# Two-layer decoder with routed experts: a down product ahead of the transposes of x, and the value product behind the first piece of each slot

**Profiler page.** How to read it: one execution, slowest core, us unless ns; L and a number is a source line. 1 busy time by engine, 2 the same in 40 slices (tenths; PEclk the granted TensorE clock), 3 DMA queues, 4 the chain that set the end, 5 groups by cost and what they waited for, 6 DMA issues and landing times. The chain is left out here.

```text
span 1233.7 us, 20736 instructions
## 1 busy us (share of the span) xinstructions
PE 1144.5 (93%) x7260; PEld 832.7 (67%) x7260; DVE 631.2 (51%) x2164; ACT 489.1 (40%) x1233; POOL 194.2 (16%) x261
## 2 busy tenths in 40 slices
PE   7999999999999999988999999996887999999986
PEld 6777877777777777665656655564555676667765
DVE  3255757565656656555411211124667777777641
ACT  4354535354545445323222222220344444454531
POOL 0101121211212112220100000004222222221000
PEclk9999999999999999999899999999788999999999
DMA  6101002020202020054311111112111333133222
GB/s 218 66 12 60 27 27 77 27 78 27 77 18 78 27 92 22 11 181 144 124 46 46 43 43 48 48 39 64 45 45 57 93 107 118 48 100 101 79 90 90
DMA packets 56055, 84.58 MB, mean 69 GB/s; under 512 B 9619, under 2 KB 38675, under 8 KB 54803
## 3 DMA queue, kind: packets, MB, share of 16 engines
q1 hardware_dynamic: 52882, 74.87, 18.6%
q0 software_dynamic: 3072, 8.39, 2.1%
HBM read 62.69 MB, written 20.55 MB: 67 GB/s over the span
## 5 line engine op out<-in xcount | busy, mean ns | idle before, releaser
L1071 PE MATMUL bank<-s_w,s_tT 128*128 x312 | 140.5, 593 | 0.6 <-ACT s_tT L975 0.6
L1002 ACT ACTIVATE s_w<-bank,s_mcol 128x256 f32<-128x256 f32 x256 | 97.0, 489 | 77.9 <-PE bank L1071 77.6
L1961 DVE CUSTOM_DVE_ANT_0 s_w<-bank,s_ki 128x256 f32<-128x256 f32 x256 | 90.6, 419 | 13.8 <-PE bank L1071 13.7
L1071 PEld LDWEIGHTS bank<-s_w,s_tT 128*128 128x128 f32 x312 | 56.2, 190 | 56.7 <-issue 56.7
L1071 PE MATMUL bank<-s_xT,s_wq 128*128 128x256 f32 x336 | 86.6, 401 | 3.4 <-ACT s_xT L860 2.3
L842 ACT ACTIVATE s_probs<-bank,s_nmax 128x256 f32<-128x256 f32 x128 | 59.5, 471 | 74.2 <-DVE s_nmax L1786 74.2
L1786 DVE TENSOR_REDUCE s_nmax<-bank 128x2 f32<-128x512 f32 x64 | 44.0, 687 | 61.1 <-PE bank L1071 61.0
L1071 PEld LDWEIGHTS bank<-s_xT,s_wq 128*128 128x128 f32 x336 | 64.3, 202 | 15.4 <-issue 4.0
L1071 PE MATMUL bank<-s_probsT,s_V 128*128 128x256 f32 x256 | 69.1, 393 | 2.9 <-ACT s_probsT L908 1.4
L1071 PE MATMUL bank<-s_KT,s_QT 128*128 128x256 f32 x256 | 66.6, 384 | 1.1 <-ACT s_probs L842 1.1
L1834 DVE TENSOR_REDUCE s_nmp_e<-bank 128x2 f32<-128x512 f32 x64 | 39.8, 685 | 43.3 <-PE bank L1071 43.3
(11 more groups left out here) (293 smaller groups left out, 2313.5 us busy)
## 6 DMA issues: line engine op xcount, KB each, us to landing
s_w<-in_w SPq DMA_DIRECT2D x24, 512.0 KB, 5.5
s_x<-rows_by_expert SPq DMA_DIRECT2D x39, 128.0 KB, 2.0
expert_out<-s_nT SPq DMA_DIRECT2D x39, 128.0 KB, 1.7
s_QT<-in_W SPq DMA_DIRECT2D x16, 256.0 KB, 3.4
s_OT<-in_W SPq DMA_DIRECT2D x4, 1024.0 KB, 6.1
s_w<-in_W SPq DMA_DIRECT2D x16, 256.0 KB, 3.2
s_w<-in_W SPq DMA_DIRECT2D x4, 1024.0 KB, 5.9
s_cT<-in_cT SPq DMA_DIRECT2D x14, 256.0 KB, 3.2
```

The costliest lines, as they stand in the source:

```text
L1002: ins = a.activation(ring1[4 * (Q % 2) + g][:, t, :], hs_ps[g][:, t, :], ACT.Exp, bias=mcol[:, c, t:t + 1])
L1071: return pe.matmul(o, l, rh, start=(k == 0), stop=(k == n - 1))
L1961: ins = v.tensor_tensor_reduce(junk[g][:, t, :], hs_ps[g][:, t, :], mask1[:], -1.0, BIG, ALU.add, ALU.min, nmp[Q % 2][:, t, 32 * g + spare ...
```

**Starting point.**

| | before |
|---|---|
| median of 3 runs | 1238.27 us (1234.82 to 1238.38) |
| profiled execution, own time / span | 1235.51 us / 1233.7 us |
| TensorE matmul busy | 1144.5 us (93%), 7260 instructions |
| VectorE busy | 631.2 us (51%) |
| ScalarE busy | 489.1 us (40%) |
| GpSimd busy | 194.2 us (16%) |
| stretch 1050 to 1100 us: TensorE / VectorE / ScalarE busy | 47.10 / 38.36 / 23.92 us |
| the same stretch: granted TensorE clock | 0.97 |
| TensorE waits for the normalised x in 850 to 1234 us | 16.7 us in 9 waits |
| TensorE waits for ScalarE's exponentials there | 4.5 us in 6 waits |
| TensorE waits for VectorE's maxima there | 2.6 + 2.2 us in 10 waits |

**Reference program.**

```python
ah = tanh(a)                                   # x3 -> scan over the tokens -> projection
y  = scan(ah, b * x);  x = layernorm(x + y @ w_out.T + b_out)
q  = (x @ Wq + bq), k = (ctx @ Wk + bk), v = (ctx @ Wv + bv)      # 16 heads of 16
x  = layernorm(x + softmax(where(mask == 0, -1e20, q k^T) / 4) v @ Wo + bo)
e  = argmax(mean(x, tokens) @ Wr + br)         # one expert of 8 for a whole sequence
x  = layernorm(x + relu(x @ W1[e] + c1[e]) @ W2[e] + c2[e])
```

**Patch.** The second half of the first down product moves ahead of x3's transposes where both exist (bodies 3 to 6). The query half Q1H moves ahead of them too in bodies 0 to 2. In every slot the value product of Q-2 moves from behind the scores to behind the transposed scores of Q-1. The last sequence's final norm and its store are done in two halves of 128 tokens.

```diff
-                for c, i in ((b + 1, X3T), (b - 2, ROUTE), (b, Q1H), (b - 3, DOWN(b - 3, 1)),
+                for c, i in ((b, Q1H) if b < 3 else (B, Q1H), (b + 1, X3T), (b - 2, ROUTE),
+                             (b, Q1H) if b >= 3 else (B, Q1H), (b - 3, DOWN(b - 3, 1)),
...
             def store_c(c):
+                if c == B - 1:
+                    for t in range(T2):
+                        sp.wait_ge(f_out, c + 1 + t)
+                        sp.dma_start(out[c, t * P:(t + 1) * P, :], xF[c % 2][:, t, :]).then_inc(out_done, 16)
+                    return
...
             for b in BODIES:                       # ScalarE
+                if has(b) and b < 3:
+                    if b > 0:
+                        HC.W.out(a, NQ * b - 1, TURN)
+                    masked_half(b, Q1H, 1, qq, (bqe, bqo), (evens, odds))
                 if has(b + 1):
                     FC.full(a, b + 1, X3T)
...
-                if has(b):
+                if has(b) and b >= 3:
                     masked_half(b, Q1H, 1, qq, (bqe, bqo), (evens, odds))
...
                     score(HC, Q, raised)           # TensorE, window
+                before()
+                if 0 <= Q < 8:
+                    if Q > 0:
+                        HC.W.out(pe, Q - 1, TURN)
+                    awake_in(WC, Q, TURN, 4)
+                if quad(Q - 1):
+                    scoreT(HC, Q - 1, tops)
                 if quad(Q - 2):
...
                     weighted(HC, Q - 2)
-                before()
-                if 0 <= Q < 8:
-                    if Q > 0:
-                        HC.W.out(pe, Q - 1, TURN)
-                    awake_in(WC, Q, TURN, 4)
-                if quad(Q - 1):
-                    scoreT(HC, Q - 1, tops)
                 if quad(Q):
                     turn_max(HC, Q)
                 after()

                 def a0():
+                    if has(b - 3) and has(b + 1):
+                        ffn_down(b - 3, 0, 1)
+                    if has(b) and b < 3:
+                        halfT(b, Q1H, 1, wq1, x4T)
                     if has(b + 1):
                         pe.wait_ge(x3_ok, b + 2)
                         turn(FC, b + 1, X3T, x3)
...
-                    if has(b - 3):
+                    if has(b - 3) and not has(b + 1):
                         ffn_down(b - 3, 0, 1)

                 def b0():
-                    if has(b):
+                    if has(b) and b >= 3:
                         halfT(b, Q1H, 1, wq1, x4T)
...
+            def last_norm(t):                      # VectorE
+                c, n = B - 1, nF
+                src, dst = rF[c % 2][:, t, :], xF[c % 2][:, t, :]
+                FC.out(v, c, DOWN(c, t))
...
+                v.bn_stats(n.st[:, t, :], src).then_inc(n.stats, 1)
...
+                v.bn_aggr(n.mv[:, t, :], n.st[:, t, :]).then_inc(n.mean, 1)
...
+                v.tensor_scalar(n.ve[:, t:t + 1], n.mv[:, t, 1:2], EPS, None, ALU.add).then_inc(n.var, 1)
+                v.wait_ge(n.root, c + t + 1)
+                v.tensor_scalar(dst, src, n.mv[:, t, 0:1], n.rstd[:, t:t + 1], ALU.subtract, ALU.mult).then_inc(f_out, 1)
```

More of the change, by code:

```diff
@@ L702, in _ @@
                     mask_load(b + 2)
-            sp.wait_ge(out_done, 16 * B)
+            sp.wait_ge(out_done, 16 * (B + 1))
         @block.gpsimd
@@ L731, in _, with root_of @@
             g.wait_ge(len_ok, 1)
+            def root_of(n, k, t):
+                g.wait_ge(n.var, k)
+                g.tensor_tensor(n.rstd[:, t:t + 1], n.ve[:, t:t + 1], half[:, t:t + 1], ALU.pow).then_inc(n.root, 1)
             def root(n, k):
@@ L816, in _ @@
                     root(nC, 2 * (b + 1) + 2)
-                if has(b - 3):
+                if has(b - 3) and b - 3 < B - 1:
                     root(nF, b - 2)
+                if b - 3 == B - 1:
+                    for t in range(T2):
+                        root_of(nF, b - 2 + t, t)
                 if has(b - 2):
@@ L1987, in add_ps @@
                 FC.out(v, c, i)
+            def last_norm(t):
+                c, n = B - 1, nF
+                src, dst = rF[c % 2][:, t, :], xF[c % 2][:, t, :]
+                FC.out(v, c, DOWN(c, t))
+                if t == 0:
+                    v.wait_ge(out_done, 16 * (c - 1))
+                v.bn_stats(n.st[:, t, :], src).then_inc(n.stats, 1)
+                v.wait_ge(n.stats, c + t + 1)
+                apart(v)
+                v.bn_aggr(n.mv[:, t, :], n.st[:, t, :]).then_inc(n.mean, 1)
+                v.wait_ge(n.mean, c + t + 1)
+                v.tensor_scalar(n.ve[:, t:t + 1], n.mv[:, t, 1:2], EPS, None, ALU.add).then_inc(n.var, 1)
+                v.wait_ge(n.root, c + t + 1)
+                v.tensor_scalar(dst, src, n.mv[:, t, 0:1], n.rstd[:, t:t + 1], ALU.subtract, ALU.mult).then_inc(f_out, 1)
             def heads_after(Q):
@@ L2013, in _ @@
                     down_out(b - 3, 0)
+                if b - 3 == B - 1:
+                    last_norm(0)
                 heads_after(4 * b)
@@ L2031, in _ @@
                     stats(nC, 2 * (b + 1) + 1, 2 * (b + 1) + 1, r)
-                if has(b - 3):
+                if b - 3 == B - 1:
+                    last_norm(1)
+                if has(b - 3) and b - 3 < B - 1:
                     FC.out(v, b - 3, DOWN(b - 3, 1))
```

**Forecast.** The prediction took TensorE to bound the second layer's full slots. Its terms, 13 us lost in slots (18 less 5), minus 4 for the down product and 2.5 at the end, gave about 6.5 us slower: 1245 us, 8 in 10 between 1229 and 1257.

**After the run.** Change in run time: +1.8%.

The changed kernel takes 1261.9 us (median of 3 runs, 1258.09 to 1263.45) against 1238.27 us: ratio 1.0182, 95% interval [1.0156, 1.0207], slower by 23.6 us. The profiled execution took 1258.09 us with a span of 1256.4 us.

A forecast was written before the change was run, and what follows sets the result against it.

The forecast's parts named there:

- TensorE is the bound in full slots: Second layer's full slots: TensorE sets the time, as transposed scores' second half waits for VectorE's last maximum.
- The value product costs 0.8 to 1.07 us a slot: Full slots: behind the transposed scores it fills no wait and delays the turn of the maxima by 0.8 to 1.07 us.
- Some 20 slots, 18 us in all: Value product's cost over some 20 full slots: 18 us, before perhaps 5 us given back.
- Earlier exponentials give back 5 us: Full slots: earlier exponentials shorten waits at the next scores, giving back perhaps 5 us and leaving 13 us lost.
- The moved down product gives back 4 us in four bodies: Wait for x's normalised rows: slow down product gone, 1.5 us a body at full clock, some 4 us over four bodies.
- the condition in the forecast: Four bodies with the moved down product: nothing gained if the lower clock falls on the next products.
- The end gives 2.5 us: Last norm by halves saves part of norm, statistics and store; with emptier last slots some 2.5 us.
- The other side at 1227 us: Clock stays up after the filled gap, maxima end early enough in most slots: 1227 us; chance of faster 0.28.

**Why the prediction was wrong.**

The direction was right, and so was the cost of a full slot; the forecast of 1245 us (1229 to 1257) was too low by 17 us. The main cause of the slowdown is the value product behind the transposed scores. Put back ahead of the first piece, with all else of the change kept, the kernel took 1237.3 us instead of 1261.9; moved alone in the kernel before, it cost 2.4% (1269.3 us against 1239.7); put behind the first piece but still ahead of the transposed scores, 1231.8 us. TensorE meets the wait for VectorE's last maximum earlier, is released no sooner, and has the 1.07 us of the value product still to do before it turns the maxima, which VectorE waits for.

In the profiled executions the kernel lost 22.7 us: 14.4 in bodies 0 to 2 and 12.6 in bodies 3 to 7, less 3.2 at the end and 1.1 ahead of the slots. Point by point:

- **TensorE is the bound in full slots.** Not in all of them. In the third slot of body 5 VectorE works without idle time from the turn of one slot's maxima to the last maximum of the next, 7.77 us before the change and after it. The value product now lies between that maximum and the next turn, so the slot grew from 9.38 to 10.38 us.
- **The value product costs 0.8 to 1.07 us a slot.** Right. The 16 slots of bodies 3 to 7 that are not at the gap lost 1.00 us each against the kernel before, and with only the value product put back they were 0.85 us shorter than in the changed kernel.
- **Some 20 slots, 18 us in all.** This is the step that failed. The count left out bodies 0 to 2, so they were priced at nothing, and they lost another 14.4 us (105.3 to 119.7 us): 6.3 us of idle time of TensorE and 8.0 us of longer busy time. In slots with an empty first piece TensorE stood up to 2.1 us for the maxima, and the granted clock between 905 and 960 us was 0.73 where it had been 0.88. Products behind such a wait ran at 1.2 instead of 2.4 GHz: a value product of 1.93 us instead of 1.07, an output projection of 3.39 instead of 1.89. The value product moved alone gives this stretch 120.8 us, so no other part of the change is needed for it. Dummy transposes laid into the waits of four of these slots brought the clock between 905 and 960 us to 0.84 and the stretch to 111.2 us. One thing stays open: with the value product put back directly behind the scores and the query half still ahead of the transposes, the stretch took 115.4 us in the profiled execution, and 109.5 us with the value product between the first piece and the transposed scores.
- **Earlier exponentials give back 5 us.** Missed. The waits did go: TensorE's named waits for the exponentials fell from 4.5 to 0.6 us over the layer, and the busy time of the scores in bodies 3 to 7 fell from 28.3 to 23.2 us, mainly in each body's first slot (in body 5 from 1.77 to 1.16 us). Yet the 16 other slots lost 1.00 us each, all of the value product. In the third slot of body 5 there was no such wait to remove, as the scores took 1.16 us before and after; whether the first slots gained by it is not shown.
- **The moved down product gives back 4 us in four bodies.** Right as a net, 3.45 us, and partly by luck, as two larger terms met. In the first slots of bodies 3 to 6 the down product's move is worth 10.0 to 11.2 us (61.75 to 51.73 us with the value product moved too, 55.18 to 44.03 without), and the value product's place costs 6.6 to 7.7. That it leaves the same gap is right: the wait for x3 in body 5 was 1.57 us instead of 1.88. But the gap was not what cost the time. With the value product between the first piece and the transposed scores, 0.97 us of that wait stayed in body 5, and the four slots took 44.13 us; with none left, 44.03. What was gained is the slow down product of 3.54 us, which had run 2.6 us past the last maximum of the slot. In the changed kernel the low clock moved to the next products, as the condition in the forecast had it (a value product of 1.94 us in body 5).
- **The end gives 2.5 us.** It gave 3.16. Only about half a microsecond is the halved norm and store: with the value product moved alone the end is already 2.66 us shorter (55.52 against 58.18).
- **The other side at 1227 us.** Its terms do not add up to that: four times 2 us, 5 us for the exponentials and 2.5 us for the end, taken from 1238.3 us, make 1222.8.

The Trainium skill, "TensorE: Matmul & The Clock Gate", section "HAM oscillation — how this bites in real kernels", tells of a kernel in which waits between groups of matmuls threw TensorE back to the lower clock, so that each next group started cold. This trace agrees but for the start: the first 8 products behind the 1.97 us wait at 926 us still ran at full speed (1.13 us), those behind them at half speed, and with dummies in that wait all ran at full speed.

**What to carry to other kernels.**

Work whose inputs are ready belongs ahead of the wait that ends last in a slot, not behind it. Follow the chain that leads to that wait, here VectorE's 7.77 us from the turn to the last maximum, and keep work out from between its end and what starts it again. Before a reorder, add up what each engine has to do before it meets the wait: here 3.1 us of scores and first piece (1.16 + 1.97) against a last maximum that ended 4.4 us after the scores began. A gap need not be closed: it was enough to move the slow product out from behind it. Count slots by what stands in them: the sparse slots at the start of the pipeline lost 1.3 us each (14.4 us in 11), the full ones 1.0, and in the sparse ones the granted clock fell as well, from 0.89 to 0.81.

**What was unexpected of the hardware.**

TensorE's busy share stayed 93% while the kernel lost 23 us. Two halves of transposed scores took 1.16 us together and 1.13 us each when a wait held them apart, so most of the wait went into busy time: 188.84 us became 201.57 us for the same matmuls at the same clock of 0.96. Behind each of the four waits of 1.97 to 2.13 us for the maxima in the first bodies, the first 8 products still took 1.13 us, and the lower clock showed only in the 8 behind them (1.34 to 1.83 us).

The first three bodies, with one and the same order on TensorE in two kernels, took 105.3 us in one execution and 109.2 in the other, with the granted clock of the stretch at 0.89 and 0.84. The Trainium skill, "TensorE: Matmul & The Clock Gate", section "What's actually happening", says that how many matmuls run cold varies from run to run of one kernel. The runs here agree with that: those of the kernel with only the value product put back spread from 1228.8 us at a mean clock of 0.976 to 1244.0 us at 0.958. A kernel near such gaps should be timed in several runs.
